# Expert numbers of eight tiles packed into one word, taken out by shift and mask on TensorE's registers

## What was changed

VectorE copies the expert numbers as floats into a zeroed row of 18 groups of eight, multiplies each group by 1, 8, 64, ... 8^7, sums each group and writes 18 integers. TensorE waits for these words in place of the table, loads a word once in eight tiles (between chunk 1 and chunk 2 of the last tile of a group), and begins each tile with a shift and a mask of the word's register into one of the four registers.

```diff
@@ -48,7 +48,7 @@
     XROWS = (NE + 1) * REGION
     NT = N // TW + NE - 1
     assert out.shape[0] == N + W and 64 < HL <= P
-    assert SL * P <= W and TU * GT % SL == 0 and TU == TL and NT <= P
+    assert SL * P <= W and TU * GT % SL == 0 and TU == TL and NT <= P and NE == 1 << 3
 
     assert NB < 2048 and XROWS + W < FAR and (NE + 1) * REGION // P < 2048 - NB
     assert x.shape[1] == P and x.shape[2] == P
@@ -91,7 +91,10 @@
         upto = sb("upto", [P, NE, NE])
         tilenum = sb("tilenum", [P, 1])
         tile_row = sb("tile_row", [1, TOPK, P], I32)
-        tile_exp = sb("tile_exp", [1, TOPK, P], I32)
+        EBITS = 3
+        blocks = -(-TOPK * NT // TU)
+        exp_weight = sb("exp_weight", [1, TU])
+        packed = sb("packed", [1, blocks], I32)
         table_probe = sb("table_probe", [P, 1])
         fill_row = sb("fill_row", [P, TOPK, NE], I32)
         h1space = sb("h1space", [P, 2400])
@@ -230,6 +233,8 @@
         tiles_le = carve(CLASSES * NE).rearrange("p (k a e) -> p k a e", k=TOPK, e=NE)
         past, pastn = [by_class() for _ in range(2)]
         tile_e, tile_s, tile_f = [carve(TOPK) for _ in range(3)]
+        exp_row = carve(blocks * TU)[0:1, :].rearrange("p (j u) -> p j u", u=TU)
+        packedf = carve(blocks)[0:1, :]
         tile_cols = carve(2 * TOPK).rearrange("p (n k) -> p n k", n=2)
         tile = [carve(GT * XN).rearrange("p (b c) -> p b c", b=GT) for _ in range(TL)]
         spot[0] += -spot[0] % 8
@@ -321,6 +326,7 @@
         tile_cols_ready = sem("tile_cols_ready")
         tile_cols_ps = sem("tile_cols_ps")
         table_ready = sem("table_ready")
+        packed_ready = sem("packed_ready")
         fill_row_ready = sem("fill_row_ready")
         fill_landed = [sem(f"fill_landed{k}") for k in range(TOPK)]
 
@@ -621,6 +627,8 @@
             pool.wait_ge(s_const, 2)
             link(pool.iota(topi[:, 1, 0:1].bitcast(I32), pattern=[[1, 1]], base=0, channel_multiplier=1))
             link(pool.tensor_copy(tilenum[:, :], topi[:, 1, 0:1].bitcast(I32)))
+            for u in range(TU):
+                link(pool.memset(exp_weight[:, u:u + 1], float(1 << EBITS * u)))
             link(pool.memset(upto[:, :, :], 1.0))
             pool.affine_select(out=upto[:, :, :], in_=upto[:, :, :], compare_op=ALU.is_ge, fill=0.0, base=0,
                                pattern=[[1, NE], [-1, NE]], channel_multiplier=0).then_inc(s_const, 1)
@@ -1089,11 +1097,16 @@
             dve.tensor_scalar(tile_cols[:, 1, :], tile_e, float(NE - 1), None, ALU.min)
             dve.scalar_tensor_tensor(out=tile_cols[:, 0, :], in0=tile_e, scalar=float(NE), in1=tile_f,
                                      op0=ALU.is_lt, op1=ALU.mult).then_inc(tile_cols_ready, 1)
+            tstep(dve.memset(exp_row, 0.0))
             dve.wait_ge(tile_cols_ps, 1)
             by_pass = bank[1][0:1, 0:2 * TOPK * P].rearrange("p (n k t) -> p n k t", n=2, k=TOPK)
-            table_v = [a.rearrange("p k t -> p (k t)")[:, 0:TOPK * NT].rearrange("p (k t) -> p k t", k=TOPK) for a in (tile_row, tile_exp)]
-            dve.tensor_copy(table_v[0], by_pass[:, 0, :, 0:NT])
-            dve.tensor_copy(table_v[1], by_pass[:, 1, :, 0:NT]).then_inc(table_ready, 1)
+            flat = exp_row.rearrange("p j u -> p (j u)")
+            table_v = [a[:, 0:TOPK * NT].rearrange("p (k t) -> p k t", k=TOPK) for a in (tile_row.rearrange("p k t -> p (k t)"), flat)]
+            dve.tensor_copy(table_v[0], by_pass[:, 0, :, 0:NT]).then_inc(table_ready, 1)
+            tstep(dve.tensor_copy(table_v[1], by_pass[:, 1, :, 0:NT]))
+            tstep(dve.tensor_tensor(exp_row, exp_row, exp_weight[:, :].unsqueeze(1).to_broadcast([1, blocks, TU]), ALU.mult))
+            tstep(dve.tensor_reduce(packedf, exp_row, AX.X, ALU.add))
+            dve.tensor_copy(packed[:, :], packedf).then_inc(packed_ready, 1)
 
             def hidden(st, off, c):
                 after(dve, act1_ready, st.g(off) * EC + c + 1)
@@ -1339,14 +1352,20 @@
                     ins = pe.transpose(bank[1][0:1, at:at + P], tile_cols[:, n, k:k + 1], ident[:, :])
             ins.then_inc(tile_cols_ps, 1)
             pe.wait_ge(expert_landed, 6 * 16)
-            pe.wait_ge(table_ready, 1)
-
-            exps = tile_exp.rearrange("p k t -> p (k t)")
+            pe.wait_ge(packed_ready, 1)
+
+            word = nc.alloc_register(mybir.EngineType.PE, "tile_experts")
             regs = [nc.alloc_register(mybir.EngineType.PE, f"tile_expert{r}") for r in range(4)]
 
-            def load_expert(st, off):
-
-                pe.reg_load(regs[(st.par + off) % 4], exps[0:1, bass.ds(st.g(off), 1)])
+            def load_block(j):
+
+                pe.reg_load(word, packed[0:1, bass.ds(j, 1)])
+
+            def unpack(st):
+
+                r, u = regs[st.par % 4], st.par % TU
+                pe.reg_alu(r, word, EBITS * u, ALU.logical_shift_right)
+                pe.reg_alu(r, r, NE - 1, ALU.bitwise_and)
 
             def expert_of(st, off):
                 return pe.snap(regs[(st.par + off) % 4], min_val=0, max_val=NE - 1)
@@ -1368,12 +1387,13 @@
             def tile_body(st):
                 if st.has(0):
                     if st.bounded and st.g() == 0:
-                        load_expert(st, 0)
+                        load_block(0)
+                    unpack(st)
                     e = expert_of(st, 0)
                     chunk(st, 0, e)
                     chunk(st, 1, e)
-                    if st.has(1):
-                        load_expert(st, 1)
+                    if st.par % TU == TU - 1 and st.has(1):
+                        load_block(st.i + (st.par + 1) // TU)
                     chunk(st, 2, e)
                 if st.has(-1):
                     s, e = st.side(-1), expert_of(st, -1)
```

## What the kernel has to compute

```python
x = x + gnn(layernorm(x), adj, ...)
flat = layernorm(x).reshape(-1, 128)                 # 16384 rows
probs = softmax(flat @ router_w.T)                   # 8 experts
topk_probs, topk_idx = top_k(probs, 2)               # then normalised to sum 1
h = silu(einsum('nc,ehc->neh', flat, w1)) * einsum('nc,ehc->neh', flat, w3)   # h has 341 columns
y = einsum('neh,ech->nec', h, w2)
out = x + sum over the two chosen experts of gate * y
```

## Baseline

| what | before |
|---|---|
| time, median of 3 runs (lowest, highest) | 1304.7 us (1301.77, 1306.88) |
| profiled execution: its time, its span | 1305.69 us, 1303.9 us |
| mean granted TensorE clock, profiled execution | 0.967 of full speed |
| busy share of the span: PE, PEld, DVE, ACT, POOL | 91%, 70%, 77%, 56%, 60% |
| chain of work that ended last: PE, "issue", DVE, POOL | 57%, 14%, 11%, 7% |
| L816, ScalarE's first step on a tile's chunk: idle before it, of that after matmul L1365 | 222.5 us, 208.4 us |
| L1363, first matmul of each product of w1 and w3: idle of PE before it, of that after the load of the tiles | 41.1 us, 24.0 us |

### Its profile

The page is one execution under the profiler, slowest core; times in us unless marked ns, Lnnn a source line. Parts: engine busy times, 40 slices in busy tenths (PEclk is TensorE's granted clock), DMA queues, the critical chain, the costliest instruction groups (busy, mean ns, idle before and its releaser), DMA issues.

```text
span 1303.9 us, 38941 instructions
## 1 busy us (share of the span) xinstructions
PE 1180.2 (91%) x11076; PEld 909.3 (70%) x11077; DVE 1010.5 (77%) x3691; ACT 731.6 (56%) x1619; POOL 787.9 (60%) x773
## 2 busy tenths in 40 slices
PE   4999999999999999999999916899999979999995
PEld 3677777776777777777767615677777767777774
DVE  5488878888888888888887744688888867888885
ACT  4465656665665656666655413565655646555653
POOL 4156656666665666667666651466666645666665
PEclk8899999999999999999999958999999989999998
DMA  3053211112121212112169336455554435444452
GB/s 113 9 141 108 76 44 61 61 53 69 47 75 40 73 49 67 54 53 69 49 140 216 84 114 137 108 119 122 119 118 107 113 89 126 117 117 115 109 131 63
DMA packets 221425, 119.75 MB, mean 92 GB/s; under 512 B 126983, under 2 KB 210546, under 8 KB 221234
## 3 DMA queue, kind: packets, MB, share of 16 engines
q1 hardware_dynamic: 202034, 74.72, 24.8%
q0 software_dynamic: 19328, 44.22, 10.5%
HBM read 41.86 MB, written 53.68 MB: 73 GB/s over the span
## 4 chain that ended last, share of the span: by engine, by line
PE 57%; issue 14%; DVE 11%; POOL 7%; DMA 4%; SPq 4%; ACT 2%; DVEq 0%; POOLq 0%; ACTq 0%
PE bank L1160 7%; PE bank L1363 7%; PE bank L1161 6%; PE bank L1162 6%; PE bank L1365 5%; PE bank L1364 5%; PE bank L1388 3%; PE bank L1387 3%; PE bank L1274 3%; PE bank L1389 3%; POOL joined L709 2%; DMA joined<-arena 1%; DVE arena L861 1%; DVE arena L932 1%; PE bank L1310 1%
## 5 line engine op out<-in xcount | busy, mean ns | idle before, releaser
L816 ACT ACTIVATE arena<-bank 128x256 f32<-128x256 f32 x426 | 163.1, 383 | 222.5 <-PE bank L1365 208.4
L1363 PE MATMUL bank<-arena,wh 128*128 128x256 f16 x852 | 236.4, 277 | 41.1 <-DMA arena<-routed_first 24.0
L1101 DVE SCALAR_TENSOR_TENSOR arena<-bank,arena 128x256 f32<-128x256 f32 x426 | 179.9, 422 | 100.1 <-ACT arena L816 88.9
L1161 PE MATMUL bank<-h1space,gwh 128*128 128x244 f16 (+5 forms) x960 | 238.9, 258 | 0.0
L1162 PE MATMUL bank<-h1space,gwl 128*128 128x244 f16 (+5 forms) x960 | 238.8, 258 | 0.0
L1160 PE MATMUL bank<-h1space,gwh 128*128 128x244 f16 (+5 forms) x960 | 236.0, 258 | 0.0
L1365 PE MATMUL bank<-arena,wl 128*128 128x256 f16 x852 | 234.5, 275 | 0.0
L1364 PE MATMUL bank<-arena,wh 128*128 128x256 f16 x852 | 234.4, 275 | 0.0
L709 POOL DMA_INDIRECT joined<-arena x142 | 151.0, 1063 | 120.2 <-DVE arena L1132 71.4
L709 POOL DMA_INDIRECT out_dram<-arena x142 | 150.1, 1057 | 96.7 <-issue 52.0
L1107 DVE TENSOR_TENSOR arena<-arena 128x256 f16<-128x256 f32 x426 | 178.4, 419 | 0.8 <-ACT arena L821 0.8
(11 more groups left out here) (214 smaller groups left out, 2858.9 us busy)
## 6 DMA issues: line engine op xcount, KB each, us to landing
arena<-routed_first SPq DMA_DIRECT2D x71, 132.0 KB
arena<-joined SPq DMA_DIRECT2D x71, 130.0 KB
xring<-in_x_dram SPq DMA_DIRECT2D x32, 256.0 KB, 2.9
arena<-in_adj_dram SPq DMA_DIRECT2D x32, 256.0 KB, 3.1
routed_first<-filler SPq DMA_DIRECT2D x9, 260.0 KB, 4.9
expert_weights<-wh SPq DMA_DIRECT2D x3, 768.0 KB
expert_weights<-wl SPq DMA_DIRECT2D x3, 768.0 KB
joined<-arena POOLq DMA_INDIRECT x142
```

What stands on the lines that cost most here:

```text
L1101: dve.scalar_tensor_tensor(out=hid[c], in0=h3_of(st, off, c), scalar=1.0 / WS, in1=act1[c], op0=ALU.mult, op1=ALU.mult).then_inc(hid_ready, 1)
L1161: pe.matmul(o, gwh[:, wt, :], xl, start=False, stop=False)
L1363: pe.matmul(o, hi[:, at], xh, start=True, stop=False)
```

## Expected

The prediction took TensorE to bound the stage where the change acts. From 1304.7 us it took 30 us for removed loads and added 7 us for shift and mask, giving 1282 us, range 1267 to 1303 us.

## On the chip

New time over old: 0.9847, so faster.

The changed kernel takes 1284.8 us (median of 4 runs, 1283.5 to 1288.0), the kernel before 1305.8 us (1301.8 to 1307.8) beside it. The ratio is 0.9847, with a 95% interval of 0.9815 to 0.9878: 20 us less, between 16 and 24.

What follows compares the result with a forecast made beforehand.

Steps and rivals of the forecast that it cites:

- TensorE as the bound: In the tile stage: TensorE sets the pace at 3.39 us per tile; VectorE (2.78 us) and GpSimd (2.2 us) have room.
- The load at 0.24 us, 124 of them, 30 us less: Between chunk 1 and chunk 2: breaks of 0.21, 0.41 and 0.11 us average 0.24; removing 124 loads saves 30 us.
- Shift and mask at 0.05 us, 7 us more: At each tile's head: added shift and mask, estimated at a quarter of a load, 0.05 us, cost 7 us over 142 tiles.
- The loads that stay: Between chunk 1 and chunk 2 of every eighth tile: 18 of 142 loads remain, at the average 0.24 us each.
- The sum: Whole kernel: 1304.7 - 30 + 7 = 1282 us, with some gain perhaps given back waiting for rows or VectorE.
- The route to a slower kernel: Before chunk 0: holding matmuls up 0.33 us per tile costs 47 us against 30 saved, near 1321 us; slower chance 0.08.
- The packing on VectorE: Before the first tile: three or four extra VectorE steps, once, while its rows still load; 1 us at most.

## Afterwards

### Why the prediction was right, and where its terms were off

**What the gain comes from.** The main cause of the 20 us is that TensorE's sequencer no longer stops for a register load in every tile. With the number of loads changed back from 18 to 142, and all else as in the changed kernel but for 14 more address operations, it took 1323.5 us, 3.0% of the time before, or 39 us, more than the changed kernel's 1284.8 us. (Shares here are differences of ratios to the kernel before, measured beside each kernel, and 1% is 13 us.) Without any load or unpacking it took 1264.6 us, so that handling the numbers had cost the kernel before 2.9%, 37 us. The record of a load is 303 ns and the sequencer goes on 362 ns after its start. When it starts in the kernel before, a median of 2 matmuls, 0.11 us apart, are still to start from what was issued earlier; the rest of the 0.36 us and of the operations after it is a gap in the array.

**TensorE as the bound** (the step: VectorE and GpSimd have room, so time saved on TensorE is time saved). Right. At full clock a tile went from 3.39 to 3.21 us, and without numbers to 3.08 us, and no other engine took over.

**The load at 0.24 us, 124 of them, 30 us less.** About right as a sum, by luck, and wrong as a reading. The three breaks that I had averaged were not typical: the longest, 0.52 us, lies in the first tile of a loop turn, which is one tile in eight and has a median of 0.51 us there. Over 140 tiles the distance between chunk 1 and chunk 2 shrank by only 18.4 us, 0.13 us per tile. Another 11.6 us came from the 18 w2 matmuls behind, which took 1.02 us and now take 0.95, and from the step to them. There the sequencer, with little lead left after the load, did not keep up with matmuls that start 0.056 us apart. I had no term for that, and the two errors cancelled.

**Shift and mask at 0.05 us, 7 us more.** This is the term that was mis-sized (and a quarter of the load's 0.24 us, from which I took it, is 0.06). A shift and a mask, a pair, cost 0.08 us per tile on average: the kernel with the pairs but no load after the first took 1276.9 us, the one with neither 1264.6 us, which is 0.9% or 12 us, with an uncertainty of about 4. On the sequencer a pair takes 0.19 us. In six tiles of eight the lead at the tile's head, a median of 8 matmuls of 0.056 us, hides about two thirds of it, and the heads there grew by 0.06 us each, near my estimate. What I left out are the first two tiles of a loop turn, where the lead is short (at the shift of the changed kernel a median of 0 and of 5 matmuls are still to start): between the same two kernels they add 6.8 and 2.1 us over 17 turns. From the kernel before to the changed one the break at the first tile grew from 0.60 to 0.92 us and at the second from 0.09 to 0.28, and the heads of all tiles together cost 9.1 us more. More work than the pair would not have been hidden: with three further register operations at each head the kernel took 1318.7 us, 2.8% or 36 us more than the changed kernel, 0.085 us for one operation.

**The loads that stay.** I had let the 18 loads pass at the common price, 4 us. They cost about 6 us, by ratios of 0.9847 with them and 0.9804 without all but the first; this is rough, as the intervals touch.

**The sum.** From 37 us of loads the kernel went to 12 us of pairs and 6 us of loads: 20 us less, where I had 23. The route to a slower kernel (shift, mask and addresses holding the matmuls up by 0.33 us in each tile) did not come, as the heads grew by 0.065 us per tile on average. Heads of 0.28 to 0.30 us, and of 0.91 in a turn's first tile, appear in the kernel with both a load and a pair in every tile, at 1323.5 us.

**The packing on VectorE**, at most 1 us and hidden: right. Two of its steps take 0.3 us each, and TensorE's tiles start no later than before.

### What to carry to other kernels

A load of a register from SBUF is no small instruction in an engine's stream: here it stopped TensorE's sequencer for 0.36 us, as long as six w2 matmuls take, and with the operation that makes its address it was worth 0.26 us of the time of each tile. Where TensorE runs on a short lead, count every register operation between its instructions at 0.09 to 0.11 us, put as few as possible behind stretches of short instructions and at a loop's jump, and look for breaks in the distances between starts, not in the busy share. A dummy instruction as a probe should have a reader, and its records must be counted before it is given a price. A load that nobody read left no record here, and the nearly unchanged time (1287.6 us) would have spoken against the loads as the cause; of four masks written per tile one had a record, and the cost of three operations would have passed for that of six.

### What the runs showed of the hardware that was not expected

The trace does have records of the sequencer's own operations; my note ahead of the prediction, that they have none, was wrong for the view of a single line. They give prices on TensorE's stream, from one start to the next: register operation 0.09 to 0.11 us (recorded 29 to 36 ns), several joined into one 0.10 to 0.13 us (recorded 42 to 65 ns), load 0.36 us (recorded 303 ns), branch back with its hint 0.37 us (0.28 and 0.09; the branch recorded 223 ns). Twice in the tile loop, at 1016 and 1269 us in the kernel before, a branch has no hint behind it; it is recorded with 88 ns and the next operation starts after 0.15 us.

The lead of the sequencer is short: at the start of a load in the kernel before, a median of 2 matmuls of 256 columns are still to start (2 to 4 in 121 of 141 tiles), at the start of the shift in the changed kernel 8 matmuls of 128 columns. The Trainium skill, "TensorE: Matmul & The Clock Gate", section "Architectural detail: the array is 16× 32×32, not 1× 128×128", gives TensorE's queue a depth of 64. The leads counted here stay far below it, with 12 matmuls as the most at any load of the kernel before.

Costs on this stream do not add: the loads cost 2.9% without the pairs in the stream and 1.0149 - 0.9804 = 3.5% with them; the pairs cost 0.9% without the loads and 1.5% with them. The excess is 0.6% with an uncertainty of about 0.35, and the two kernels that lack the pairs differ from each other in more than the loads. The traces fit the reading that each takes the lead that would have hidden the other: at the shift 8 matmuls are still to start in the changed kernel, and 4 with a load in every tile.
